# Score matmuls over both token halves at once, with zero-filled keys, in a transformer layer

## What was changed

Queries stay as they are, with tokens of both halves in one column group. Keys take twice the columns: for each pair of tokens, 32 columns with the first half's keys above zeros and 32 with the second half's keys below zeros. One matmul with 128 rows and 64 key columns then gives the scores of both halves: 128 a tile, not 256. They are put out in four bursts (slots 16, 18, 20, 22). The zeros are written once; each key product is copied out in two copies of 64 partitions. The two masks of a pair are matmuls of 64 rows, on different row halves. Buffers are moved to make room: two exponent buffers, not four, and some that share a place. The weight sums go into slots 4 to 15.

```diff
-XNT_SLOT = {17: (0,), 18: (1,), 19: (2,), 20: (3,), 21: (4, 5), 22: (6, 7)}
+XNT_SLOT = {18: (0, 1), 20: (2, 3), 21: (4, 5), 22: (6, 7)}
-SCORE_SLOT = {16: (0, 0), 17: (0, 1), 18: (0, 2), 19: (0, 3), 20: (1, 0), 21: (1, 1), 22: (1, 2), 23: (1, 3)}
-SUM_SLOTS = (0, 1, 3, 4, 6, 7, 9, 10, 12, 13, 15, 16, 18, 19, 21, 22)
+SCORE_SLOT = {16: (0, 0), 18: (0, 1), 20: (1, 0), 22: (1, 1)}
+SUM_SLOTS = (4, 5, 6, 7, 8, 8, 9, 10, 10, 11, 12, 13, 13, 14, 15, 15)
...
-    mask = np.where(r[:, None] == c[None, :], 0.0, NEG).astype(ml_dtypes.bfloat16)
+    mask = np.zeros((128, 192), dtype=ml_dtypes.bfloat16)
+    for row in (0, 64):
+        mask[row, 0:128], mask[row + 1, 0:128] = NEG * (1 - odd), NEG * odd
+        mask[row, 128:192], mask[row + 1, 128:192] = odd[:64], 1 - odd[:64]
...
-                    for half in range(2):
-                        t.matmul(PS[pr][half][:], c_id[:], c_mask[:], start=True, stop=False)
-                for j in range(4 * qd, 4 * qd + 4):
+                    for i in range(2):
+                        rows = slice(64 * i, 64 * i + 64)
+                        t.matmul(PS[pr][i][:].rearrange("p (n c) -> p n c", c=64), c_mask[rows, 0:128],
+                                 c_mask[rows, 128:192].rearrange("p c -> p () c").broadcast_to([64, 8, 64]),
+                                 start=True, stop=False)
+                for j in range(8):
+                    w = pr * 16 + q * 8 + j
                     for b in range(4):
-                        for half in range(2):
-                            col = ((pr * 16 + j) * 4 + b) * 32
-                            cs = slice(col, col + 32)
-                            rows = slice(64 * half, 64 * half + 64)
-                            ins = t.matmul(PS[pr][half][32 * b:32 * b + 32, j * 32:(j + 1) * 32],
-                                           q_sb[rows, cs], k_sb[rows, cs], start=False, stop=(j == 15))
-                if qd == 3:
-                    ins.then_inc(SM["t_S"], 1)
+                        n = w * 4 + b
+                        ins = t.matmul(PS[pr][q][32 * b:32 * b + 32, j * 64:(j + 1) * 64],
+                                       q_sb[:, n * 32:(n + 1) * 32], k_sb[:, n * 64:(n + 1) * 64],
+                                       start=False, stop=(j == 7))
+                ins.then_inc(SM["t_S"], 1)
...
-                if c < 8:
-                    ins = sc.mul(dst, src, 0.125)
+                if c // 8 == 1:
+                    for u in range(2):
+                        rows = slice(64 * u, 64 * u + 64)
+                        dst = k_sb[rows, :].rearrange("p (w b u h t) -> p u b w h t", b=4, u=2, h=16, t=2)[:, u, :, :, h:h + 2, :]
+                        ins = sc.copy(dst, src[rows])
...
```

More of the change, by code:

```diff
@@ L48, in _consts @@
     ident = np.eye(128, dtype=ml_dtypes.bfloat16)
-    r = np.arange(128) % 2
-    c = np.arange(512) % 2
-    mask = np.where(r[:, None] == c[None, :], 0.0, NEG).astype(ml_dtypes.bfloat16)
+    odd = np.arange(128) % 2
+    mask = np.zeros((128, 192), dtype=ml_dtypes.bfloat16)
+    for row in (0, 64):
+        mask[row, 0:128], mask[row + 1, 0:128] = NEG * (1 - odd), NEG * odd
+        mask[row, 128:192], mask[row + 1, 128:192] = odd[:64], 1 - odd[:64]
     ones = np.ones((128, 128), dtype=np.float32)
@@ L134, in build_nc @@
             "a_abs", "t_sum", "v_scale", "v_q",
-            "g_zero", "v_st1", "g_rs1", "v_xn", "t_xnT", "a_xnT", "t_qkv", "a_qkv",
+            "g_zero", "v_kz", "v_st1", "g_rs1", "v_xn", "t_xnT", "a_xnT", "t_qkv", "a_qkv",
             "t_S", "v_s1", "a_exp", "v_pT", "t_Vt", "a_Vt", "t_AV", "a_AV", "u_AV", "t_pj", "v_pe",
@@ L156, in build_nc @@
         v_th = at("v_th", [128, 4096], BF16, 120 * KB)
-        q_sb = at("q_sb", [128, 4096], BF16, 80 * KB)
-        k_sb = at("k_sb", [128, 4096], BF16, 88 * KB)
+        k_sb = at("k_sb", [128, 8192], BF16, 80 * KB)
         xn_fm = [at(f"xn_fm{i}", [128, 4096], BF16, 96 * KB + 8 * KB * i) for i in range(2)]
@@ L163, in build_nc @@
         v_sb = at("v_sb", [128, 4096], BF16, 168 * KB)
[L164 to L168, removed]
+        sm = [at(f"sm{i}", [128, 512], F32, 176 * KB + 2 * KB * i) for i in range(2)]
+        pT = [at(f"pT{i}", [128, 512], BF16, (180 * KB, 181 * KB, 182 * KB, 217 * KB + 768)[i]) for i in range(4)]
+        q_sb = at("q_sb", [128, 4096], BF16, 183 * KB)
         stage = [at(f"stage{i}", [128, D], F32, 191 * KB + 4 * KB * i) for i in range(2)]
         q8 = [at(f"q8_{i}", [128, D], FP8, 199 * KB + KB * i) for i in range(8)]
+        c_ones = at("c_ones", [128, 128], F32, 206 * KB)
         tq = at("tq", [128, 4 * D], FP8, 207 * KB)
+        acc_sb = at("acc_sb", [128, NQ], F32, 207 * KB)
         tqd = at("tqd", [128, 4 * 512], FP8, 211 * KB)
@@ L174, in build_nc @@
         c_id = at("c_id", [128, 128], BF16, 215 * KB)
[L175 to L179, removed]
+        c_first = at("c_first", [128, 128], BF16, 215 * KB + 256)
+        c_mask = at("c_mask", [128, 192], BF16, 215 * KB + 512)
+        smx = at("smx", [128, 128], F32, 215 * KB + 896)
+        lns = at("lns", [128, 64], F32, 216 * KB + 384)
+        p_sb = at("p_sb", [128, 512], BF16, 216 * KB + 768)
+        neg8 = at("neg8", [128, D], FP8, 216 * KB + 768)
         COFF = (151, 0, 16, 32, 82, 68, 54, 100)
@@ L331, in sync_body @@
                         load_gu(3)
-                        sync.wait_ge(SM["t_S"], 2 * nt)
+                        sync.wait_ge(SM["t_S"], 4 * nt)
                         load_gu(4)
@@ L561, in qkv, with scores @@
                 ins.then_inc(SM["t_qkv"], 1)
-            def scores(it, pr, qd):
-                if qd == 0:
+            def scores(it, pr, q):
+                if q == 0:
                     if pr == 0:
                         t.wait_ge(SM["a_qkv"], 24 * it + 16)
+                        if it == 0:
+                            t.wait_ge(SM["v_kz"], 2)
                         if it >= 1:
@@ L605, in av @@
                     t.wait_ge(SM["v_s1"], 4 * (a + 1))
-                t.wait_ge(SM["v_pT"], 4 * a + 2 * pr + half + 1)
+                t.wait_ge(SM["v_pT"], 4 * a + 2 * pr + 2)
                 t.wait_ge(SM["a_Vt"], 8 * a + 4 * pr + 4)
@@ L614, in av @@
                         col = (pr * 16 + j) * 128 + half * 64
+                        g = 2 * (j % 8) + half
                         o3 = P[6 + b % 2][64 * (b // 2):64 * (b // 2) + 64, :].rearrange("p (h t) -> p h t", h=16)
                         ins = t.matmul(o3[:, :, 2 * j:2 * j + 2],
-                                       v_th[rows, col:col + 64], pT[2 * pr + half][rows, j * 32:(j + 1) * 32],
+                                       v_th[rows, col:col + 64], pT[2 * pr + j // 8][rows, g * 32:(g + 1) * 32],
                                        start=True, stop=True)
@@ L778, in qkv_ev @@
                 if it >= 1 and c == 0:
-                    sc.wait_ge(SM["t_S"], 2 * it)
+                    sc.wait_ge(SM["t_S"], 4 * it)
                 if it >= 1 and c == 16:
@@ L783, in qkv_ev @@
                 src = P[c % 2][:].rearrange("p (hh b w t) -> p b w hh t", hh=2, b=4, t=2)
-                dst = [q_sb, k_sb, v_sb][c // 8][:].rearrange("p (w b h t) -> p b w h t", b=4, h=16, t=2)[:, :, :, h:h + 2, :]
-                if c < 8:
-                    ins = sc.mul(dst, src, 0.125)
-                else:
-                    ins = sc.copy(dst, src)
+                if c // 8 == 1:
[3 more added lines that the diff above has]
+                        ins = sc.copy(dst, src[rows])
+                else:
+                    dst = (v_sb if c >= 16 else q_sb)[:].rearrange("p (w b h t) -> p b w h t", b=4, h=16, t=2)[:, :, :, h:h + 2, :]
+                    if c < 8:
+                        ins = sc.mul(dst, src, 0.125)
+                    else:
+                        ins = sc.copy(dst, src)
                 ins.then_inc(SM["a_qkv"], 1)
@@ L798, in expo @@
                 sc.wait_ge(SM["v_s1"], 4 * it + 2 * pr + half + 1)
-                sc.activation(sm[2 * pr + half][:], sm[2 * pr + half][:], AF.Exp).then_inc(SM["a_exp"], 1)
+                sc.activation(sm[half][:], sm[half][:], AF.Exp).then_inc(SM["a_exp"], 1)
             def av_ev(a, pr, half):
@@ L815, in take_p1 @@
                 if n == 0:
-                    sc.wait_ge(SM["t_S"], 2 * nt)
+                    sc.wait_ge(SM["t_S"], 4 * nt)
                     sc.wait_ge(SM["v_q"], NQ)
@@ L965, in soft1 @@
                 mx = smx[:, 32 * i:32 * i + 16]
-                v.wait_ge(SM["t_S"], 2 * it + pr + 1)
+                v.wait_ge(SM["t_S"], 4 * it + i + 1)
                 v.reduce_max(mx, S3, axis=AX.X, negate=True)
                 v.drain()
-                TT(sm[i][:].rearrange("p (j k) -> p j k", j=16), S3,
+                TT(sm[half][:].rearrange("p (j k) -> p j k", j=16), S3,
                    mx.rearrange("p j -> p j ()").broadcast_to([128, 16, 32]), ALU.add).then_inc(SM["v_s1"], 1)
@@ L973, in soft2 @@
                 i = 2 * pr + half
```

(10 more changed lines are left out.)

## What the kernel has to compute

```python
# attention is over the 16 heads of one token
qkv = einsum('bnm,fm->bnf', layernorm(x), Wqkv).reshape(b, n, 16, -1)   # q, k, v of 64 each
attn = softmax(einsum('bnhd,bngd->bnhg', q, k) / 8.0, axis=-1)
x = x + einsum('bni,mi->bnm', einsum('bnhg,bngd->bnhd', attn, v).reshape(b, n, -1), Wproj) + bproj
# then x + down(silu(gate(h)) * up(h)) of h = layernorm(x), with
# ternary weights (scale: mean |w|) and 8-bit activations
...
```

## Where the time went without the edit

| | us |
|---|---|
| median of 3 runs | 3877.71 |
| lowest and highest run | 3640.86, 4001.57 |
| span of the profiled execution (slowest core) | 3641.0 |
| fastest core in it | 3615.2 |
| TensorE busy | 3479.8 (96%) |
| VectorE, ScalarE, GpSimd busy | 2654.0 (73%), 1528.9 (42%), 1167.1 (32%) |

### One profiled run, no edit

The page is one execution under the profiler, slowest core; times in us unless marked ns, Lnnn a source line. Parts: engine busy times, 40 slices in busy tenths (PEclk is TensorE's granted clock), DMA queues, the critical chain, the costliest instruction groups (busy, mean ns, idle before and its releaser), DMA issues.

```text
span 3641.0 us, 90352 instructions; the slowest of 8 cores (3615.2 to 3641.0 us)
## 1 busy us (share of the span) xinstructions
PE 3479.8 (96%) x34466; PEld 1942.7 (53%) x34498; DVE 2654.0 (73%) x3505; ACT 1528.9 (42%) x1962; POOL 1167.1 (32%) x1634
## 2 busy tenths in 40 slices
PE   6899999989999999999999999999999999999996
PEld 5677777766777644444444444444444444444442
DVE  2344337887778787788788878888788778887873
ACT  2565554433334343444344434443444344434431
POOL 1111112333333223343333333333343334333433
PEclk9999999999999999999999999999999999999998
DMA  9666765556665667787778777887788778777977
GB/s 185 200 190 193 210 211 172 179 178 197 204 212 176 221 178 171 177 189 183 174 187 185 180 175 184 183 177 176 184 186 183 173 180 187 182 174 182 185 170 175
DMA packets 504166, 674.13 MB, mean 185 GB/s; under 512 B 364160, under 2 KB 364416, under 8 KB 501888
## 3 DMA queue, kind: packets, MB, share of 16 engines
q0 software_dynamic: 108720, 366.04, 39.1%
q1 hardware_dynamic: 395024, 302.32, 34.6%
HBM read 501.49 MB, written 89.13 MB: 162 GB/s over the span
## 4 chain that ended last, share of the span: by engine, by line
PE 81%; DVE 6%; DMA 4%; DVEq 4%; issue 3%; ACT 1%; SPq 1%; POOL 0%; ACTq 0%; POOLq 0%
PE pp L688 39%; PE pp L711 19%; PE pp L557 13%; PE pp L636 5%; DVE q L1028 1%; DMA xk<-xnb 1%; DMA x_ln<-x 1%; PE pp L539 1%; DVEq L1027 1%; PE pp L559 1%; PE pp L616 1%; DVE m L1129 1%; PE pp L598 1%; PE pp L580 1%; DMA wgu_scr<-tq 1%
## 5 line engine op out<-in xcount | busy, mean ns | idle before, releaser
L688 PE MATMUL pp<-wgu,xk 128*128 128x512 fp8e4 x4096 | 946.7, 379 | 3.4 <-ACT T L832 3.4
L489 POOL DMA_DIRECT2D ring<-wdn_scr x896 | 487.0, 544 | 1352.4 <-PE pp L711 1212.7
L711 PE MATMUL pp<-ring,dA 128*128 128x512 fp8e4 x3584 | 868.0, 381 | 24.6 <-DMA dA<-mh 16.4
L557 PE MATMUL pp<-xn_fm,wqkv_sb 128*64 128x256 bf16 x6144 | 749.3, 278 | 12.6 <-issue 11.1
L559 PE MATMUL pp<-xn_fm,wqkv_sb 128*64 128x256 bf16 x6144 | 750.2, 278 | 5.8 <-issue 5.7
L688 PE MATMUL pp<-wgu,xS 128*128 128x512 fp8e4 x3072 | 715.0, 379 | 7.7 <-DVE T L1104 7.2
L557 PEld LDWEIGHTS pp<-xn_fm,wqkv_sb 128*64 128x64 bf16 x6144 | 655.8, 112 | 71.0 <-issue 47.9
L688 PEld LDWEIGHTS pp<-wgu,xk 128*128 128x128 f16 x4096 | 399.7, 98 | 488.5 <-issue 9.0
L559 PEld LDWEIGHTS pp<-xn_fm,wqkv_sb 128*64 128x64 bf16 x6144 | 656.0, 112 | 3.6 <-issue 3.4
L711 PEld LDWEIGHTS pp<-ring,dA 128*128 128x128 f16 x3584 | 351.0, 98 | 455.7 <-issue 40.2
L688 PEld LDWEIGHTS pp<-wgu,xS 128*128 128x128 f16 x3072 | 298.9, 98 | 374.5 <-issue 20.7
(11 more groups left out here) (105 smaller groups left out, 3257.7 us busy)
## 6 DMA issues: line engine op xcount, KB each, us to landing
ring<-wdn_scr POOLq DMA_DIRECT2D x896, 256.0 KB, 4.5
x_ln<-x SPq DMA_DIRECT2D x64, 512.0 KB, 7.0
stage<-wuT POOLq DMA_DIRECT2D x64, 512.0 KB, 4.8
stage<-wgT POOLq DMA_DIRECT2D x64, 512.0 KB, 5.0
x_res<-x SPq DMA_DIRECT2D x64, 512.0 KB, 10.1
stage<-wdT POOLq DMA_DIRECT2D x64, 512.0 KB, 4.7
xnew_scr<-x_res SPq DMA_DIRECT2D x64, 512.0 KB, 5.9
xnb<-xnew_scr SPq DMA_DIRECT2D x64, 512.0 KB, 4.4
```

Of the source, the lines that this page charges most:

```text
L489: g.dma_start(out=ring[w % 6][:], in_=wdn_h[DN_OPERAND[h // 4], :, 4 * (h % 4):4 * (h % 4) + 4, :].rearrange("p m f -> p (m f)")).then_inc ...
L557: t.matmul(bank[0:64, hh * 256:(hh + 1) * 256], w, xf[:, m * 512:m * 512 + 256], start=(m == 0), stop=(m == 7))
L688: ins = t.matmul(bank[:, h * 512:(h + 1) * 512], row[:, m * 128:(m + 1) * 128], w[:, m * 512:(m + 1) * 512], start=(m == 0 and i in (0, 1, ...
L711: ins = t.matmul(P[4 + i % 2][:], rows[i][:, m * 128:(m + 1) * 128], ring[w % 6][:, (m % 4) * 512:(m % 4 + 1) * 512], start=(m == 0 and i ...
```

## Forecast, written ahead of the run

The prediction took TensorE's own matmuls to bound the sixteen attention tiles, the only part changed. From 3641 us it took 31 for scores and masks and 10 for idle pieces, added 10 for packed sums: 3610 us, range 3575 to 3655.

## On the chip

The edit cost 2.4% of the run time.

The changed kernel took 3735.87 us (median of 4 runs; the lowest 3727.64). Some executions of either kernel were disturbed (the cores of one die, sometimes of both, ran at a lower granted clock and took longer, which is why the median before, 3877.71 us, stands so high), and the ratios and times from here on are those of undisturbed ones. The ratio to the kernel before is 1.024, with a 95% interval of 1.0216 to 1.0265: slower by 2.4%, some 90 us.

The account below looks back on a forecast made before the run.

Parts of the forecast that it names:

- the price of the packed sums: Attention tiles with weight sums: ScalarE held waiting for loads delays the QKV copies behind it, charged 10 us over six tiles.
- the strongest way to the other side: Packed sums outrun loaded weights, TensorE stalls some 12 us in each of six tiles, VectorE swallows later savings; about 3675 us.
- What the scores were to bring: Attention scores: four bursts fewer save 1.6 us a tile, masks 0.4 us; 31 us over 16 tiles, plus 10 us idle.
- 10 us of idle pieces: TensorE idled 23.0 us ahead of score matmuls without visible releaser; half as many instructions may save 10 us of it.
- the size of the saving on TensorE: Score bursts and masks in attention: 2.0 us saved a tile, with a wider burst still taking about 0.23 us.
- the saving on the masks: A pair's two masks, 0.38 us on the chain, put at half when side by side on row halves: 0.4 us a tile.
- The idle pieces at four borders fewer: Score burst borders in attention: each idle piece takes 0.16 us, counted in the 1.6 us a tile from four bursts fewer.
- The doubled key copies: Each key copy (585 ns) becomes two, some 4.7 us more ScalarE a tile, in idle slots and off the path.
- The feed-forward stage was untouched: The two later thirds of the kernel, the gate/up and down products, were said to be unaffected by the change.

## Review

### Why the prediction was wrong

**The outcome.** The forecast was 3610 us, 0.8% faster, in a range of 3575 to 3655 us; the kernel came out 2.4% slower, near 3735 us. The main cause is the new slots of the weight sums, not the score matmuls. With nothing but those slots changed, the old kernel took 3739.81 us; with nothing but those slots put back, the changed kernel took 3640.32 us (ratio 0.9978, 0.9947 to 1.0009).

**The step that failed: the price of the packed sums.** The forecast charged 10 us for them, by the 28.0 us that ScalarE had waited for their loads; measured, they cost 90 to 95 us. The forecast did name the stall (ScalarE runs out of loaded weights and holds the copies that TensorE waits for) as the strongest way to the other side, but at 12 us a tile and 3675 us. The mechanism was the right one, its size was wrong: tiles 1 to 6 went from 73.1 to 89.4 us (91.1 us with the sums packed in the old kernel), and ScalarE's wait from 28.0 to 171.5 us.

A wait measured at one spacing says little about another. Spread over all 24 slots, as before, a sum came every 4.6 us (73.1 us over 16). With two buffers, a buffer comes round after the landing of its load (a median of 5.2 to 5.4 us), the sum itself (1.15 us) and the 0.5 to 0.6 us from its end to the issue of the next load, about 7 us, so there is a piece every 3.5 us. Packed, sixteen pieces stand in twelve slots, and in tile 3 of the kernel before these slots took 39.48 us, 2.5 us a piece. Two pieces are loaded ahead, and fourteen at 3.5 us need 49 us, by this estimate some 9 us more than the slots have, before landings longer than the median (up to 10.6 us) and the clock come in. Measured, the twelve slots of tile 3 took 48.98 us, and the other twelve 40.31 us instead of 35.44. All of these numbers but the landing were in the profile before; there it was 4.5 us, which gives 3.1 us a piece and 43 us for fourteen. So that profile already showed the loads to fall short by some 4 us a tile, or 24 us in six tiles, more than twice what was charged, though not by how much in the end.

**It is the head start of the loads, not the mean rate of the DMA engines.** With the sums still packed, but four buffers, tiles 1 to 6 took 71.7 us and the kernel 0.9952 of the time before (0.9921 to 0.9983); the twelve slots took 39.48 us again, with the DMA engines busy 0.72 of them, where the slow kernel had 0.60. With two buffers and loads of a quarter of the bytes the tiles still took 79.9 us. But a single load is late when the DMA engines are full: in the ten longest waits of ScalarE for a load in the slow kernel (3.8 to 10.8 us) they were busy 0.90 of the time or more, in the one read in full with loads and stores of x beside them. Four buffers carry ScalarE over such a stretch, two do not. The mean pace alone would not say so: with loads of a quarter, which landed after a median of 3.2 to 3.9 us, it comes to 2.7 us a piece and 38 us for fourteen, which fits, and the tiles were slow all the same. Single landings of up to 9.4 us and slots that hold two sums are the likely rest; they were not told apart.

**A cost that was left out: the clock.** In the slow tiles TensorE stood idle for 75 of 400 us, 23 before. The first matmuls after an idle piece of 5.20 us took 0.42 us instead of 0.27, and the granted clock was 0.54 in that stretch, near its lower level of 1.2 GHz; over the 400 us it was 0.91, before it was 0.98. The Trainium skill ("TensorE: Matmul & The Clock Gate", section on what is actually happening) has the clock as one of two levels, 1.2 GHz after idle and 2.4 GHz when kept busy, and the trace agrees. A stall on another engine is so paid for twice. Counted on the middle core from the first QKV matmul of tile 1 to that of tile 6, the idle time rose from 2.9 to 17.1 us a tile, and the busy time, with fewer matmuls, from 71.1 to 73.9 us: the second payment is the smaller one.

**What the scores were to bring, 31 us and 10 us of idle pieces, did not come.** With the sums out of the way the rest of the change gained about 8 us, inside its interval. Two steps were wrong. The first is the size of the saving on TensorE. A burst of the wider matmuls was put at the old 0.23 us, and the pair of masks at half of its 0.38 us. The chain of the changed kernel has 0.35 us for a burst (L586) and 0.32 us for the masks (L579):

```profile
358.92 0.32 PE pp L579 x2
359.24 0.35 PE pp L586 x32
```

The masks before cost more than the row of 0.38 us says, since it is one matmul of the pair, and the other most likely stands in the idle piece ahead of it:

```profile
1160.30 0.38 PE L573 MATMUL pp<-c_mask,c_id 128*128 128x512 bf16 x1 [0.16 <-issue]
```

So four bursts cost 1.40 us where eight cost 1.84, and the two pairs of masks 0.64 us where they cost some 1.08; the saving on the masks came out at the 0.4 us of the forecast, but by luck, from a row misread. The idle pieces at four borders fewer give at most 0.16 us each (others in the same stretch are 0.13 and 0.05 us). Together that is 1.1 to 1.5 us a tile, or 17 to 24 us in all, not 31.

The second step is the larger one: all sixteen tiles were taken to run at TensorE's pace. From 160 to 560 us TensorE's matmuls are 94% of the chain of the kernel before. From 640 to 1240 us, in the tiles with quantization, they are 50% of it, VectorE has 33% and DMA 7%; the largest shares there:

```profile
by line: PE pp L557 27.4%; PE pp L636 13.4%; issue 7.9%; DVE q L1028 6.7%; DVEq L1027 5.4%; DMA wgu_scr<-tq 3.8%; DVE ln L938 2.8%; PE pp L559 2.4%; DVEq L940 2.4%; PE pp L539 2.0%; DVEq L985 2.0%; DMA stage<-wdT 1.9%; DVE tq L1040 1.7%; DV
```

These nine tiles took 77.7 us each before, 77.9 us with the new scores and the sums back in their old slots, and 77.7 us with one key copy left out besides. The idle pieces at the scores fell from 23.0 to 10.1 us as forecast, but with the new scores and the sums back in their old slots the waits of the transposes for ScalarE rose from 4.2 to 45.8 us: time saved ahead of a fixed appointment is spent waiting for it. Behind the appointment stand the loads of the weights and VectorE's order of work (a load of 11.60 us, then quantization, then softmax, then ScalarE's copies). The granted clock fell as well, from 0.97 to 0.99 on the eight cores to 0.95 to 0.97. Loads of a quarter for the quantization brought these tiles to 76.4 us and the kernel to 0.9906 of the time before (0.9861 to 0.9951); what the rest of the pace is made of stays open. So does why tiles 1 to 6 gained only half a microsecond in that kernel (73.1 to 72.6 us), where TensorE had held the chain; in that run DMA has 10% of the chain there, before it had none.

**What held.** The doubled key copies are off the path as far as the runs can tell: with the sums in their old slots and one of the two copies left out the kernel took 3630.28 us in one run, with both 3630.80 to 3648.75 us. The feed-forward stage was untouched: the time after the last mask grew by 3.0 us only (91.7 less 88.7).

### What to carry to other kernels

Before moving a job that consumes loads into fewer slots, work out the pace that its buffers allow (landing plus use plus issue, over the number of buffers) and compare it with the pace of the slots; a small total wait at the old spacing is no price for the new one. If the pace is short, or has little to spare while other transfers run, add buffers before anything else: here two more turned 1.024 into 0.9952. And count fewer instructions as a gain only in stretches whose chain runs through that engine, read stretch by stretch; where it meets another engine's fixed order every tile, the gain turns into a wait.

### What the runs showed of the hardware

A load of 128 KB landed after a median of 3.2 to 3.9 us and one of 512 KB after 5.2 to 5.4 us in the same slots: four times the bytes took only about one and a half times as long. With up to four loads in flight each took longer (median 7.1 us), and yet the sums kept up. One asked for at 403.82 us, ahead of a stretch in which the DMA engines were full (1.01 of their time, 389 GB/s), landed after 8.41 us. The Trainium skill ("DMA: Bandwidth & Descriptors", section "Anatomy of one DMA") gives a load a fixed part of about 2.0 us and a part by its bytes; its formula makes 2.3 us of 128 KB and 3.2 us of 512 KB, as an estimate. The traces agree in kind: the shortest landing of 512 KB was 3.4 us, and the medians lie above both, with other transfers under way.

Matmuls of 128 rows and 64 columns, in the same number per burst as those of 64 rows and 32 columns, took 0.35 us on the chain and not 0.23. Halving their number did not halve the time on the chain, but cut it by a quarter (1.84 to 1.40 us a tile).
